# A graph network with a mixture of experts on one core: the second layer's experts change from dense products to tokens sorted into expert queues

## The chip, the core and the metric

The kernel runs on one core of one Trainium2 chip. Its engines each follow their own list of instructions in order: TensorE (PE), VectorE (DVE), ScalarE (ACT), GpSimd (POOL) and SyncE (SP). POOL issues the gathers by index, SP and ACT issue plain transfers. The metric is the device time of the launch in microseconds.

## The reference

There are 12500 nodes of 256 features and 200000 edges sorted by destination, denser at low node numbers. The computation is

```
t  = layernorm(x)
h1 = relu(gcn(t,  W1, b1));  h2 = relu(gcn(h1, W2, b2))
x  = x + h2
t  = layernorm(x);  top two of 8 experts by t @ router_w.T, weights w from the two logits
x  = x + t + sum over the two experts of w * (gelu(t @ w1[e] + b1[e]) @ w2[e] + b2[e])
```

`gcn` multiplies by a 256x256 matrix, gathers the row of each edge's source, weights it and sums it at the edge's destination. All arithmetic is float32. Only two of the eight experts count for a token.

## The kernel before

Nodes are cut into 98 blocks of 128. Edges are cut into 392 groups of 512, each group four tiles of 128 edges. For a group, POOL issues four indirect gathers (L591) that bring one row of 1 KB per edge from a table in DRAM (`ytab`) into `msg`; there are five such buffers (MR = 5), and the gathers of a group wait until PE has finished the group five before it. DVE builds for each tile a 128x96 selection matrix (`selection`, L1387), PE multiplies rows by selection (`group`, `products`, L984), and DVE adds the 96 columns of sums to the accumulator `accbuf` at the group's first node (`add`, L1396). Groups go from the last to the first, so blocks become complete from the high numbers down.

The first layer does this for 325 groups; 67 groups of the most linked nodes are instead done with dense matrices in six phases (rows loaded by SP in `load_rows`, products at L1050). It writes the second layer's table to `ytab` in 98 slots (`store_y2`).

The second layer is one loop of 98 slots and two more to drain. A slot has four groups and the work of one complete block: PE turns the block's sums (L918), DVE adds bias and residual, takes mean and variance, and normalizes (`linear`, `residual`, `moments`, `newton`, `token`); PE turns the token (L951) and computes the router's logits (L959); DVE takes the two largest. In the next slot the same block goes through all eight experts: `hidden` (two by two products of 128x128, L969), gelu on ACT (L728), `project` (two products of 256 columns, L978), and DVE adds the weighted bias (`bias`, L1541) and the weighted product (`share`, L1529). SP loads the block's `x` (`load_x2`, L499) and stores the result (`store_out`, L505). The order on every engine is written out by hand; semaphores carry every hand-over.

Of the kernel before, what the change touches and what calls it, by code (L numbers as in the profile page):

```python
# [12 lines left out]
P = 128  # L13
# [8 lines left out]
MR = 5  # L22
# [53 lines left out]

assert NG1 == NG - GD and 0 < SHORT < NI - 2 and KW <= 512 and NS1 >= NI and GD <= GQ and PIECES * HB == NB and TILES <= HOT
assert NB % 2 == 0 and NG * GE >= NEDGE and FULLC == GC - 1 and R * GT == 16 and NI == NB == YS * (NI // YS) == 2 * NS and NG == NS * SG == GQ * QG and QG == GC
# [23 lines left out]
def build(nc, x, src, dst, ew, gw1, gb1, gw2, gb2, rw, ew1, eb1, ew2, eb2, out):  # L102
# [14 lines left out]
    ptab = nc.dram_tensor("ptab", [1, 1], F32).ap()  # L117

# [10 lines left out]
    resb = sb("resb", [P, 2 * D])  # L129
# [43 lines left out]
    work = sb("work", [P, 11 * D])  # L173
# [38 lines left out]
    loT, hiT, dstT = msgw[:, 0:NT], msgw[:, NT:2 * NT], msgw[:, 2 * NT:3 * NT]  # L212

    NH = NB // 2
    stats = msgw[:, 3 * NT:3 * NT + NH * 6].rearrange("p (b t) -> p b t", t=6)
    minus_mean, square_sum = (msgw[:, 3 * NT + (6 + n) * NH:3 * NT + (7 + n) * NH] for n in range(2))
# [10 lines left out]
    iota = sb("iota", [P, P])  # L227
# [11 lines left out]
    tslot = sb("tslot", [1, 5, NSL], I32)  # L239
# [4 lines left out]
    gw = [sb(f"gw{l}", [P, KD, D]) for l in range(2)]  # L244
    gb = [sb(f"gb{l}", [P, D]) for l in range(2)]
# [3 lines left out]
    b2_s = [*(gw[l][:, k, :] for l in range(2) for k in range(KD)), gb[0], lin, free, sb("b2_last", [P, D])]  # L249
    xS = [sb(f"xS{u}", [P, D]) for u in range(2)]  # L250
    yS = xS
    unread = [t.rearrange("p (k n) -> p k n", k=KD) for t in (xS[1][:, :], b2_s[-1][:, :])]
    h1, h1T = tok, tokS[0]
    res = [resb[:, u * D:(u + 1) * D] for u in range(2)]
    rw_s, b1_r = res[0][0:NEXP, :], res[1][0:NEXP * KD, 0:P]
# [19 lines left out]
    psH = [pb(f"psH{i}") for i in range(2)]  # L275
# [15 lines left out]
    ps_tok, ps_lg = psT[:, 0:D], psT[:, D:D + NEXP]  # L291

# [47 lines left out]
    s_x = [sem(f"s_xin{j}") for j in range(NB // XS)]  # L340
# [18 lines left out]
    s_y1out = [sem(f"s_y1out{i}") for i in range(YS)]  # L359
# [42 lines left out]
    s_out = sem("s_out")  # L402

# [28 lines left out]
    def late(eng, l, body):  # L432
# [10 lines left out]
        with eng.Fori(1, NB // 2) as j:  # L443
            for u in range(2):
                body(Slot(j * 2 + (slots + 1 + u), (slots + 1 + u) % 2, pair=j + (NI // 2 + 1), **places(j * 2 + u)))

    def wait(eng, s, count):
        if not isinstance(count, int):
            eng.wait_ge(s, count)
        elif count > 0:  # L450
            eng.wait_ge(s, count)

# [14 lines left out]
    def _(sp):  # L467
# [52 lines left out]
        for k in range(YS):  # L520
            sp.wait_ge(s_y1out[k], NB // YS * 16)
        for k in range(1, NS1 + 1):
# [4 lines left out]
            store_y2(Slot(k, k % 2, col=slot_word(sp, C1, k)))  # L527
        with sp.If(general(sp) > 0):
# [6 lines left out]
        slots = {}  # L535
        for k in range(1, NI + 3):
            if k <= NI:
                slots[k] = Slot(k, k % 2, row=slot_word(sp, ROW, k))
                load_x2(slots[k])
            if k > 2:  # L540
                store_out(slots.pop(k - 2))
        with sp.If(general(sp) > 0):
# [3 lines left out]
        sp.wait_ge(s_out, NI * 16)  # L546

    @block.gpsimd
    def _(pool):
        pool.memset(ident[:, :], 0.0).then_inc(s_const, 1)  # L550
        pool.iota(iota[:, :], [[1, P]], base=0, channel_multiplier=0, allow_small_or_imprecise_dtypes=True).then_inc(s_const, 1)
# [6 lines left out]
        for t in range(NS):  # L558
# [5 lines left out]
            if 2 * SB <= t < 2 * SB + GC:  # L564
# [3 lines left out]
                          allow_small_or_imprecise_dtypes=True).then_inc(s_iota, 1)  # L568
# [1159 lines left out]
```

## Time and profile before

Three runs took 4111.7, 4113.49 and 4115.15 us, median 4113.49. The profiled execution has a span of 4112.4 us.

| engine | busy us | share | instructions |
|---|---|---|---|
| PE | 3701.8 | 90% | 26207 |
| DVE | 2946.8 | 72% | 10219 |
| POOL | 2786.8 | 68% | 2930 |
| ACT | 816.6 | 20% | 2532 |

The shares are means over stages: a prologue until the first gather at 226 us, the first layer until 1914 us, the second until the end. In 40 slices of the span, PE's digit is 9 from slice 20 on, and POOL's 6 or 7 there, 7 before. POOL's busy time does not hold the short gaps between its gathers.

### The profile page before, as it was taken

Reading aid. Unit: us, or ns where it says so; the run is one execution under the profiler, and the core shown is the slowest. Engines: PE = TensorE matmul, PEld = TensorE weight load, DVE = VectorE, ACT = ScalarE, POOL = GpSimd, SP = SyncE. Lnnn points to the kernel's source line nnn. Section 1 sums busy time; section 2 is a strip of 40 time slices with the busy share of each in tenths; the row PEclk is TensorE's granted clock in tenths of the full one; section 3 lists DMA queues with packets and bytes.
Section 4 is the critical chain, followed back from the end, with each engine's and each line's share of the span. In section 5 each row is a group of like instructions: output and inputs, shape, how many; then the busy total and the mean of one; then the engine's idle time right before and its main releaser. Section 6 shows DMA issues by size and latency. Waiting matters only on the chain.

```text
span 4112.4 us, 80199 instructions
## 1 busy us (share of the span) xinstructions
PE 3701.8 (90%) x26207; PEld 3416.6 (83%) x26208; DVE 2946.8 (72%) x10219; ACT 816.6 (20%) x2532; POOL 2786.8 (68%) x2930
## 2 busy tenths in 40 slices
PE   6868878888888788776999999999999999999999
PEld 6656677777777677665999999999999999999999
DVE  6768838857474745322788888888888888888887
ACT  4400000000010000000222222222222222222222
POOL 3167777777777777776776766666766666666663
PEclk9879989999999999876999999999999999999999
DMA  6243453354545455533333333333333333333332
GB/s 158 93 120 113 120 169 113 114 163 120 160 121 172 117 164 150 172 112 105 114 114 109 111 106 109 110 106 109 110 106 109 110 107 109 110 106 109 109 106 58
DMA packets 273302, 492.68 MB, mean 120 GB/s; under 512 B 61086, under 2 KB 179937, under 8 KB 272884
## 3 DMA queue, kind: packets, MB, share of 16 engines
q0 software_dynamic: 137664, 376.10, 32.4%
q1 hardware_dynamic: 126906, 105.30, 8.4%
q10 hardware_dynamic: 8314, 6.06, 0.6%
q8 instruction: 219, 3.59, 0.4%
q14 instruction: 199, 1.63, 0.1%
HBM read 448.55 MB, written 38.67 MB: 118 GB/s over the span
## 4 chain that ended last, share of the span: by engine, by line
PE 69%; POOL 9%; DVE 9%; issue 6%; DMA 5%; ACT 1%; DVEq 1%; SPq 1%; POOLq 0%; ACTq 0%
PE part L984 20%; PE psH L969 17%; PE psY L978 17%; POOL msg L591 8%; PE psY L1050 3%; DMA work<-ytab 3%; PE psY L1042 3%; PE psH L984 3%; PE psG L934 2%; DVE wbuf L1594 2%; DVE sel L1387 2%; DVE wbuf L1588 1%; DMA ytab<-msg 1%; DVE wbuf L1587 1%; PE psG L915 1%
## 5 line engine op out<-in xcount | busy, mean ns | idle before, releaser
L591 POOL DMA_INDIRECT msg<-ytab,srcT x2868 | 2737.4, 954 | 1184.8 <-issue 787.3
L984 PE MATMUL part<-sel,msg 128*128 128x96 f32 x8880 | 1125.3, 282 | 67.4 <-DMA msg<-ytab,srcT 67.1
L984 PEld LDWEIGHTS part<-sel,msg 128*128 128x128 f32 x8880 | 1105.1, 200 | 86.0 <-DMA msg<-ytab,srcT 41.7
L969 PEld LDWEIGHTS psH<-work,wbuf 128*128 128x128 f32 x6272 | 809.6, 192 | 35.4
L978 PE MATMUL psY<-wbuf,work 128*128 128x256 f32 x3136 | 822.2, 385 | 0.0
L969 PE MATMUL psH<-work,wbuf 128*128 128x128 f32 x6272 | 812.3, 275 | 0.0
L728 ACT ACTIVATE work<-psH,b_s 128x128 f32<-128x128 f32 x1568 | 491.1, 364 | 1408.8 <-PE psH L969 1408.8
L1387 DVE TENSOR_SCALAR sel<-iota,relT,ewT 128x96 f32<-128x96 f32 x2868 | 755.9, 343 | 2.0 <-ACT accbuf L673 1.2
L1396 DVE TENSOR_TENSOR accbuf<-accbuf,part 128x192 f32 x555 | 194.8, 351 | 530.8 <-PE part L984 530.3
L978 PEld LDWEIGHTS psY<-wbuf,work 128*128 128x128 f32 x3136 | 535.7, 191 | 40.6 <-ACT work L728 0.3
L1042 PE MATMUL psY<-wbuf 128*128 128x196 f32 x1072 | 288.8, 374 | 113.7 <-DVE wbuf L1594 77.7
L984 PE MATMUL psH<-sel,msg 128*128 128x96 f32 x2592 | 334.5, 286 | 43.7 <-DMA msg<-ytab,srcT 43.6
L984 PEld LDWEIGHTS psH<-sel,msg 128*128 128x128 f32 x2592 | 325.4, 202 | 51.9 <-DMA msg<-ytab,srcT 50.0
L1529 DVE SCALAR_TENSOR_TENSOR work<-psY,comb,work 128x256 f32<-128x256 f32 x686 | 328.5, 479 | 18.5 <-PE psY L978 6.9
L1042 PEld LDWEIGHTS psY<-wbuf 128*128 128x128 f32 x1072 | 169.5, 196 | 199.7 <-DVE wbuf L1588 154.8
L1594 DVE TENSOR_TENSOR wbuf<-wbuf,psY 128x196 f32 x536 | 196.3, 366 | 93.7 <-PE psY L1042 57.8
L1050 PE MATMUL psY<-wbuf,work 128*128 128x128 f32 x1176 | 182.0, 310 | 76.4 <-DMA work<-ytab 76.2
L1050 PEld LDWEIGHTS psY<-wbuf,work 128*128 128x128 f32 x1176 | 162.5, 216 | 88.4 <-DMA work<-ytab 76.2
L1541 DVE SCALAR_TENSOR_TENSOR work<-gw,comb,work 128x256 f32<-128x256 f32 x392 | 190.2, 485 | 45.6 <-issue 34.2
L708 ACT ACTIVATE accbuf<-psT 128x256 f32 x98 | 37.7, 384 | 871.9 <-PE psT L942 871.9
L1396 DVE TENSOR_TENSOR accbuf<-accbuf,psH 128x192 f32 x162 | 56.7, 350 | 206.1 <-PE psH L984 204.3
L1587 DVE TENSOR_SCALAR wbuf<-iota,work 128x128 f32<-128x128 f32 x536 | 166.4, 310 | 0.0
(250 smaller groups left out, 2810.1 us busy)
## 6 DMA issues: line engine op xcount, KB each, us to landing
msg<-ytab,srcT POOLq DMA_INDIRECT x2868
work<-ytab SPq DMA_DIRECT2D x294, 128.0 KB, 3.0
ytab<-xS SPq DMA_DIRECT2D x99, 128.0 KB, 2.1
ytab<-msg SPq DMA_DIRECT2D x98, 128.0 KB, 1.8
xS<-in_x SPq DMA_DIRECT2D x98, 128.0 KB, 2.6
out<-resb SPq DMA_DIRECT2D x98, 128.0 KB
accbuf<-in_x SPq DMA_DIRECT2D x97, 128.0 KB, 2.9
wbuf<-in_L_ffn_w ACTq DMA_DIRECT2D x2, 2048.0 KB, 15.5
```

What stands on the lines that cost most here:

```text
L591: pool.indirect_dma_start(msg[:, r * GT + j, :], None, ytab[l], bass.IndirectOffsetOnAxis(ap=srcT[:, g * GT + j:g * GT + j + 1].bitcast(U3 ...
L728: g = act.activation(hS[:, e % 2, m, :], psH[e % 2][:, m * P:(m + 1) * P], ACT.Gelu, bias=b1_s[:, e, m:m + 1])
L969: mm = pe.matmul(psH[e % 2][:, m * P:(m + 1) * P], w1_s[:, e, k, m * P:(m + 1) * P], tokS[s.u][:, k, :], start=(k == 0), stop=(k == KD - 1))
L978: mm = pe.matmul(psY[e % 2][:, 0:D], hS[:, e % 2, m, :], w2_s[:, e, m, :], start=(m == 0), stop=(m == KD - 1))
L984: m = pe.matmul(slot[:, h * W:(h + 1) * W], msg[:, tile0 + j, h * P:(h + 1) * P], sel[:, sel0 + j, :], start=(j == 0), stop=(j == GT - 1))
L1042: pe.matmul(psY[b % 2][:, 0:KW], low_s[b % HOT], key_s[b % HOT], start=True, stop=True).then_inc(s_outer, 1)
L1050: m = pe.matmul(psY[k][:, 0:DW], rows_in[j % TB][:, k * P:(k + 1) * P], mat[:, b * DW:(b + 1) * DW], start=b == 0, stop=b == HB - 1)
L1387: t = v.tensor_scalar(sel[:, r * GT + j, :], iota[:, 0:W], relT[:, g * GT + j:g * GT + j + 1], ewT[:, g * GT + j:g * GT + j + 1], ALU.is_e ...
L1396: v.tensor_tensor(to, to, sums[:, 0:KD * W].rearrange("p (k w) -> p k w", k=KD), ALU.add).then_inc(s_added, 1)
L1529: v.scalar_tensor_tensor((front if e < NEXP - 1 else res)[s.u][:, :], psY[e % 2][:, 0:D], comb[s.u][:, e:e + 1], front[s.u][:, :], ALU.mul ...
L1587: v.tensor_scalar(low_s[b % HOT], iota[:, :], low_t[:, t:t + 1], None, ALU.is_equal)
L1594: v.tensor_tensor(to, to, psY[b % 2][:, 0:KW].rearrange("p (h d) -> p h d", d=WT), ALU.add).then_inc(s_mat, 1)
```

## The change

In the second layer each block's tokens are no longer put through all eight experts. For a block, DVE finds each token's two experts, PE counts them with two small products (`rank2`), DVE works out where in its experts' queues each token goes, and builds a 128x256 matrix of zeros and ones (`places2`); PE sorts the tokens with it (`sort2`), and ACT copies 64 columns for each expert to the end of that expert's queue in SBUF, at an offset read from a table (`to_rings`). In each slot two or three experts (`VISITS`; all eight over three slots, and all eight after the last block) take the first 128 columns of their queue through `hidden2`, gelu, and `project2` with the bias as a third product, 270 tiles in all instead of 784; ACT copies the result, SP stores the 128 rows to a table in DRAM (`ytile`), and ACT moves the rest of the queue up. Eleven slots after a block's sorting POOL gathers the two result rows of each of its tokens (`rows_of`, two indirect gathers), DVE adds them, weighted, to the token (`sum2`), and SP stores the block.

Around this: MR falls from 5 to 4 and the space that holds POOL's transfer descriptors to 4096; the first layer's SP queue also fills `ytile` once, in 66 transfers of 512 KB; blocks are taken in fixed order, one a slot; the general path (for inputs that break the bounds) runs after the loop if a queue overflowed. The diff, cut to what runs:

```diff
-MR = 5
+MR = 4
...
+WIN, ROOM, RING = 64, 192, 256
+CAP = 4096
+RE = CAP + P
+FILL, FILLS = 4, NEXP * RE // P // 4
+BEHIND, KEEP = 11, 16
+VISITS = [[(0, 1, 2), (3, 4, 5), (6, 7)][k % 3] for k in range(NI - 3)] + [(0, 1, 2, 3), (4, 5, 6, 7), tuple(range(NEXP))]
+TILES2 = [e for v in VISITS for e in v]
+TAT = [sum(len(v) for v in VISITS[:k]) for k in range(NI + 1)]
...
+def done_by(c):
+    two = [[n for n, x in enumerate(TILES2) if n >= TAT[c - 1] and x == e][0:2][-1] for e in range(NEXP)]
+    return max(two)
...
+    ytile = nc.dram_tensor("ytile", [NEXP * RE, D], F32).ap()
...
+    got = [[new[:, (7 + 2 * u + c) * D:(8 + 2 * u + c) * D] for c in range(2)] for u in range(2)]
...
+                rows = ytile[(k - 1) * FILL * P:k * FILL * P, :].rearrange("(r p) d -> p r d", p=P)
+                sp.dma_start(rows, gb[1][:, :].unsqueeze(1).broadcast_to([P, FILL, D])).then_inc(s_spare, 16)
...
+        def load_x(k):
+            b, n = node_rows(k)
+            wait(sp, s_x2, k - 2)
+            sp.dma_start(xS[k % 2][0:n, :], x[b * P:b * P + n, :]).then_inc(s_xl[k % 2], 16)
+        def store_tile(n, k):
+            e, u = TILES2[n], n % 2
+            if n == TAT[k - 1]:
+                sp.wait_ge(m_ints, k)
+            row = words(sp, tint[0:1, k % 2, 2 * NEXP + e:2 * NEXP + e + 1], 1, 0, NEXP * RE - P)[0]
+            sp.wait_ge(m_yC, n + 1)
+            stored(sp, n - 2)
+            sp.dma_start(ytile[bass.ds(row, P), :], ysb[u]).then_inc(m_ystore[u], 16)
+        def store_sum(c):
+            b, n = node_rows(c)
+            sp.wait_ge(m_sum, c)
+            sp.dma_start(out[b * P:b * P + n, :], got[c % 2][1][0:n, :]).then_inc(m_out[c % 2], 16)
+        load_x(1)
+        for i in range(1, NI + 2):
+            if i < NI:
+                load_x(i + 1)
+            if i > 1:
+                for n in range(TAT[i - 2], TAT[i - 1]):
+                    store_tile(n, i - 1)
+            if i > BEHIND + 1:
+                store_sum(i - BEHIND - 1)
+        for c in range(NI + 1 - BEHIND, NI + 1):
+            store_sum(c)
...
+        def gather(q, g):
+            r = q % MR
+            wait(pool, s_part, q - MR + 1)
+            for j in range(GT):
+                pool.indirect_dma_start(msg[:, r * GT + j, :], None, ytab[q >= NG1], bass.IndirectOffsetOnAxis(
+                    ap=srcT[:, g * GT + j:g * GT + j + 1].bitcast(U32), axis=0)).then_inc(s_msg[r], 16)
...
+        def rows_of(c):
+            u = c % 2
+            pool.wait_ge(m_place, c)
+            stored(pool, done_by(c) + 1)
+            wait(pool, m_out[u], 16 * (uses(c) - 1))
+            for n in range(2):
+                pool.indirect_dma_start(got[u][n], None, ytile, bass.IndirectOffsetOnAxis(
+                    ap=gidx[:, c % KEEP, n:n + 1], axis=0)).then_inc(m_got[u], 16)
+        for i in range(NI):
+            for n in range(CUM2[i], CUM2[i + 1]):
+                gather(NG1 + n, NG - 1 - n)
+                if n == CUM2[i] + 1 and i > BEHIND:
+                    rows_of(i - BEHIND)
+        for c in range(NI - BEHIND, NI + 1):
+            rows_of(c)
...
+        def to_rings(k):
+            act.wait_ge(m_ints, k)
+            begin = words(act, tint[0:1, k % 2, 0:NEXP], NEXP, 0, 2 * P)
+            at_c = words(act, tint[0:1, k % 2, NEXP:2 * NEXP], NEXP, 0, ROOM)
+            act.wait_ge(m_sorted, k)
+            wait(act, m_ring, k - 1)
+            wait(act, m_moved, TAT[k - 1])
+            for e in range(NEXP):
+                t = act.activation(ring[:, e, :, bass.ds(at_c[e], WIN)], psD[:, :, bass.ds(begin[e], WIN)], ACT.Copy)
+            t.then_inc(m_ring, 1)
...
+        def gelu2(n, j):
+            e = TILES2[n]
+            act.wait_ge(m_h, n + 1)
+            wait(act, m_y, n - 1)
+            for m in range(KD):
+                g = act.activation(hidS[n % 2][:, m, :], psH[j % 2][:, m * P:(m + 1) * P], ACT.Gelu, bias=b1_s[:, e, m:m + 1])
+            g.then_inc(m_gelu, 1)
+        def result2(n):
+            act.wait_ge(m_y, n + 1)
+            stored(act, n - 1)
+            act.activation(ysb[n % 2], psY[n % 2][:, 0:D], ACT.Copy).then_inc(m_yC, 1)
+        def move_up(n):
+            e = TILES2[n]
+            act.activation(ring[:, e, :, 0:WIN], ring[:, e, :, P:P + WIN], ACT.Copy).then_inc(m_moved, 1)
...
+        for i in range(1, NI + 2):
+            s, last = i if i <= NI else None, i - 1
+            tiles = range(TAT[last - 1], TAT[last]) if last else []
+            if s:
+                sums2(s)
             if last:
+                to_rings(last)
             if s:
+                token2(s)
+            for j, n in enumerate(tiles[0:2]):
+                gelu2(n, j)
             if s:
+                turned2(s)
+            for n in tiles[0:2]:
+                result2(n)
+                move_up(n)
             if s:
+                tanh2(s)
+            for j, n in enumerate(tiles[2:]):
+                gelu2(n, j)
+                result2(n)
+                move_up(n)
...
+        def rank2(k):
+            pe.wait_ge(m_pairs, k)
+            pe.matmul(ps_rank[:, 0:2 * NEXP], ones, oo[:, :, :].rearrange("p a e -> p (a e)"), start=True, stop=True)
+            pe.matmul(ps_rank[:, 2 * NEXP:3 * NEXP], before, oo[:, 0, :], start=True, stop=True).then_inc(m_rank, 1)
+        def sort2(k):
+            pe.wait_ge(m_place, k)
+            wait(pe, m_gelu, TAT[k - 1])
+            for m in range(KD):
+                t = pe.matmul(psD[:, m, 0:D], tok2[:, m * P:(m + 1) * P], place2, start=True, stop=True)
+            t.then_inc(m_sorted, 1)
+        def hidden2(n, j, k):
+            e = TILES2[n]
+            pe.wait_ge(m_ring, k)
+            if j > 1:
+                pe.wait_ge(m_gelu, n - 1)
+            for m in range(KD):
+                for kk in range(KD):
+                    t = pe.matmul(psH[j % 2][:, m * P:(m + 1) * P], w1_s[:, e, kk, m * P:(m + 1) * P], ring[:, e, kk, 0:P],
+                                  start=(kk == 0), stop=(kk == KD - 1))
+            t.then_inc(m_h, 1)
+        def project2(n):
+            e = TILES2[n]
+            pe.wait_ge(m_gelu, n + 1)
+            wait(pe, m_yC, n - 1)
+            at_p, at_c = e % 4 * 32, e // 4 * D
+            pe.matmul(psY[n % 2][:, 0:D], ones[at_p:at_p + 1, :], b2_r[at_p:at_p + 1, at_c:at_c + D], start=True, stop=False)
+            for m in range(KD):
+                t = pe.matmul(psY[n % 2][:, 0:D], hidS[n % 2][:, m, :], w2_s[:, e, m, :], start=False, stop=(m == KD - 1))
+            t.then_inc(m_y, 1)
+        pe.wait_ge(s_const, 5)
+        pe.wait_ge(s_experts, 32 + NEXP * 16)
         for i in range(NI + 2):
+            s, last = i if 0 < i <= NI else None, i - 1
+            groups = list(range(CUM2[i], CUM2[i + 1])) if i < NI else []
+            tiles = range(TAT[last - 1], TAT[last]) if last > 0 else []
+            if groups:
+                group(1, groups[0])
+            if last > 0:
+                sort2(last)
             if s:
+                lin2(s)
+            if groups:
+                group(1, groups[1])
+            for j, n in enumerate(tiles[0:2]):
+                hidden2(n, j, last)
+            if groups:
+                group(1, groups[2])
             if s:
+                turn_tok2(s)
+            for n in tiles[0:2]:
+                project2(n)
             if s:
+                logits2(s)
+            for j, n in enumerate(tiles[2:3]):
+                hidden2(n, j + 2, last)
+            for n in groups[3:]:
+                group(1, n)
+            for j, n in enumerate(tiles[2:]):
+                project2(n)
+                if j + 3 < len(tiles):
+                    hidden2(n + 1, j + 3, last)
+            if s:
+                rank2(s)
...
+        def linear2(k):
+            b, _ = node_rows(k)
+            v.wait_ge(s_lin[1], k)
+            then(v.scalar_tensor_tensor(x22, ps_lin2, dinv[:, b:b + 1], gb[1][:, :], ALU.mult, ALU.add))
+            v.sem_inc(s_linD[1], 1)
+            v.wait_ge(s_xl[k % 2], uses(k) * 16)
+            then(v.scalar_tensor_tensor(x22, x22, 0.0, xS[k % 2][:, :], ALU.max, ALU.add))
+            v.sem_inc(s_x2, 1)
...
+        def front2(k):
+            b, _ = node_rows(k)
+            v.wait_ge(s_tok, k)
+            v.tensor_tensor(xblock(b), x22.rearrange("p (k n) -> p k n", k=KD), tok2.rearrange("p (k n) -> p k n", k=KD), ALU.add)\
+                .then_inc(s_front, 1)
...
+        def places2(k):
+            v.wait_ge(m_rank, k)
+            then(v.tensor_copy(state[:, 0:3 * NEXP], ps_rank))
+            v.sem_inc(m_rankC, 1)
+            bounds = state[:, NEXP:5 * NEXP].rearrange("p (a e) -> p a e", a=2)[:, :, 0:NEXP]
+            then(v.tensor_tensor(spot[:, :, :], bounds, state[:, RANK].unsqueeze(1).broadcast_to([P, 2, NEXP]), ALU.add))
+            for c in range(2):
+                t = v.tensor_tensor(pairs[:, c, :, :], spot[:, :, :], eq[:, 0, c, :].unsqueeze(1).broadcast_to([P, 2, NEXP]), ALU.mult)
+            then(t)
+            then(v.tensor_reduce(loc[:, :], pairs[:, :, :, :].rearrange("p c w e -> p (c w) e"), axis=AX.X, op=ALU.add))
+            v.tensor_scalar(gidx[:, k % KEEP, :], loc[:, 1:4:2], float(NEXP * RE - P), None, ALU.min)
+            wait(v, m_sorted, k - 1)
+            then(v.tensor_scalar(place2, iota[:, :], loc[:, 0:1], None, ALU.is_equal))
+            v.scalar_tensor_tensor(place2, iota[:, :], loc[:, 2:3], place2, ALU.is_equal, ALU.add).then_inc(m_place, 1)
...
+        def sum2(c):
+            b, _ = node_rows(c)
+            v.wait_ge(m_got[c % 2], uses(c) * 32)
+            first, second = (t.rearrange("p (k n) -> p k n", k=KD) for t in got[c % 2])
+            then(v.scalar_tensor_tensor(first, first, wts2[:, c % KEEP, 0:1], xblock(b), ALU.mult, ALU.add))
+            v.scalar_tensor_tensor(second, second, wts2[:, c % KEEP, 1:2], first, ALU.mult, ALU.add).then_inc(m_sum, 1)
...
+            turn2(0)
             if s:
+                linear2(s)
+                moments2(s)
+                for n in range(3):
+                    newton2(n)
+                norm2(s)
+            turn2(1)
+            if i > BEHIND + 1:
+                sum2(i - BEHIND - 1)
             if s:
+                front2(s)
+            turn2(2)
             if s:
+                router2(s)
+            turn2(3)
             if s:
+                weights2(s)
+                places2(s)
+                counts2(s)
...
-    nc = bacc.Bacc("TRN2", target_bir_lowering=False, num_devices=1)
+    nc = bacc.Bacc("TRN2", target_bir_lowering=False, num_devices=1, dynamic_dma_scratch_size=4096)
```

POOL, in the middle of the second layer. Before (`ytab1` is the second layer's table, `s_part` PE's finished groups):

```order
L591 DMA msg<-ytab1,srcT 128x256 [waits s_part]
L591 DMA msg<-ytab1,srcT 128x256 x3
L591 DMA msg<-ytab1,srcT 128x256 [waits s_part]
L591 DMA msg<-ytab1,srcT 128x256 x3
L591 DMA msg<-ytab1,srcT 128x256 [waits s_part]
L591 DMA msg<-ytab1,srcT 128x256 x3
```

Now, in the same place (`m_out0` and `m_out1` are the stores of finished blocks, `m_place` the sorting, `m_ystore` the tiles' stores):

```order
L724 DMA msg<-ytab1,srcT 128x256 [waits s_part]
L724 DMA msg<-ytab1,srcT 128x256 x3
L752 DMA new<-ytile,gidx 128x256 [waits m_ystore1,m_out1,m_ystore0,m_place]
L752 DMA new<-ytile,gidx 128x256
L724 DMA msg<-ytab1,srcT 128x256 [waits s_part]
L724 DMA msg<-ytab1,srcT 128x256 x3
```

Two gathers per slot stand between the second and the third group's, with three kinds of waits of their own.

PE, one slot in the second layer. Before, from the turn of the sums (`psG<-ident`) on; `psH` and `psY` are the experts' products, `part` the message sums:

```order
L918 MATMUL psG<-ident,work 128x128 x2
L978 MATMUL psY1<-wbuf,work 128x256 x2
L969 MATMUL psH1<-work,wbuf 128x128 x4
L978 MATMUL psY0<-wbuf,work 128x256 x2
L969 MATMUL psH0<-work,wbuf 128x128 x4
L984 MATMUL part1<-sel,msg 128x96 x8
```

Now, a slot with three tiles, from its first two hidden products (`psD<-old,wbuf`) on:

```order
L1351 MATMUL psD<-old,wbuf 128x128 x8
L1209 MATMUL part0<-sel,msg 128x96 x8
L1323 MATMUL psG<-ident,old 128x128 x2
L1360 MATMUL psY1<-new 128x256
L1362 MATMUL psY1<-wbuf,new 128x256 x2
L1360 MATMUL psY0<-new 128x256
L1362 MATMUL psY0<-wbuf,new 128x256 x2
L1329 MATMUL psG<-rwT,old 128x8 x2
L1351 MATMUL psD<-old,wbuf 128x128 x4
L1209 MATMUL part1<-sel,msg 128x96 x8
L1360 MATMUL psY1<-new 128x256
L1362 MATMUL psY1<-wbuf,new 128x256 x2
```

The expert products between the groups have gone from eight pairs to three, and the third tile's output product now follows the slot's last group.

## Rows read from the trace of the kernel before

**Rows 1.** Windows: length; PE, PEld, DVE, ACT, POOL busy us; clock, DMA.

```profile
640.00:860.00 220.00, 185.71 (x1179) 154.54 (x1178) 186.34 (x668) 21.86 (x60) 167.02 (x175) 1.00 0.39 114
1665.00:1840.00 175.00, 128.37 (x733) 115.37 (x732) 58.21 (x210) 14.30 (x39) 132.59 (x140) 0.79 0.47 140
2200.00:3000.00 800.00, 800.00 (x6096) 770.13 (x6096) 665.47 (x2360) 214.15 (x691) 553.79 (x582) 1.00 0.38 108
```

**Rows 2.** Groups by line, 2000 to 3900 us (count | busy us, mean ns | idle before).

```profile
L591 POOL DMA_INDIRECT msg<-ytab,srcT x1387 | 1324.2, 955 | 576.3 <-issue 354.8 <-PE part L984 221.4
L978 PE MATMUL psY<-wbuf,work 128*128 128x256 f32 x2759 | 723.7, 385 | 0.0
L969 PE MATMUL psH<-work,wbuf 128*128 128x128 f32 x5512 | 712.5, 275 | 0.0
```

**Rows 3.** Timeline of SP's queue in layer two (start us, duration us, instruction).

```profile
3022.06 0.35 SPq L505 DMA_DIRECT2D out<-resb  x1
...
3044.04 0.36 SPq L505 DMA_DIRECT2D out<-resb  x1
```

**Rows 4.** POOL's waits, 1910 to 4056 us (total us, times, longest).

```profile
POOL msg L591 <- issue: 404.1, 1320, 0.5
POOL msg L591 <- PE part L984: 240.3, 247, 1.9
```

**Rows 5.** Timeline of POOL where layer two begins.

```profile
1913.97 0.95 POOL L591 DMA_INDIRECT msg<-ytab,srcT  x1 [21.33 <-DMA ytab<-xS]
1915.22 0.95 POOL L591 DMA_INDIRECT msg<-ytab,srcT  x1 [0.30 <-issue]
```

**Rows 6.** Timeline of one slot, all engines, 3000 to 3022 us.

```profile
3003.05 0.38 PE L918 MATMUL psG<-ident,work 128*128 128x128 f32 x2
...
3003.27 1.03 PE L978 MATMUL psY<-wbuf,work 128*128 128x256 f32 x4
3003.42 0.48 DVE L1529 SCALAR_TENSOR_TENSOR work<-psY,comb,work 128x256 f32<-128x256 f32 x1
...
3004.14 1.05 PE L969 MATMUL psH<-work,wbuf 128*128 128x128 f32 x8
...
3006.78 1.92 PE L984 MATMUL part<-sel,msg 128*128 128x96 f32 x16
3006.99 0.63 ACT L728 ACTIVATE work<-psH,b_s 128x128 f32<-128x128 f32 x2 [1.13 <-PE psH L969]
...
3014.26 0.38 ACT L715 ACTIVATE work<-psT 128x256 f32<-128x256 f32 x1 [1.35 <-PE psT L951]
...
3015.82 0.51 PE L959 MATMUL psT<-rwT,work 128*128 128x8 f32 x4
```

**Rows 7.** Chain of waits, 1945 to 1952 us (start us, us, what).

```profile
1947.75 2.69 DMA msg<-ytab,srcT
1950.43 0.04 issue
```

**Rows 8.** DMA issues (count, KB each, median us to landing).

```profile
work<-ytab SPq DMA_DIRECT2D x294, 128.0 KB, 3.0
ytab<-xS SPq DMA_DIRECT2D x99, 128.0 KB, 2.1
...
wbuf<-in_L_ffn_w ACTq DMA_DIRECT2D x2, 2048.0 KB, 15.5
```

**Rows 9.** Timeline of POOL, the last gather.

```profile
4054.69 0.95 POOL L591 DMA_INDIRECT msg<-ytab,srcT  x1 [0.30 <-issue]
```

**Rows 10.** POOL's waits in layer one, 226 to 1892 us.

```profile
POOL msg L591 <- issue: 383.3, 1257, 0.5
...
POOL msg L591 <- PE part L984: 34.9, 28, 4.7
```

**Rows 11.** Timeline of POOL in layer one, 938 to 946 us.

```profile
944.50 0.95 POOL L591 DMA_INDIRECT msg<-ytab,srcT  x1 [3.58 <-PE part L984]
```

**Rows 12.** Instructions on tile msg (min/median/max ns).

```profile
L591 POOL DMA_INDIRECT msg<-ytab,srcT x2868: 940/946/1200, 226.3 to 4054.7; - x192
```

More of the change, by code:

```diff
@@ L534, in _ @@
         sp.wait_ge(s_y2C, NS1)
[L535 to L542, printed above, removed]
+        sp.wait_ge(s_spare, 16 + FILLS * 16)
+        def load_x(k):
[25 more added lines that the diff above has]
+            store_sum(c)
+        for u in range(2):
+            sp.wait_ge(m_out[u], NI // 2 * 16)
+        sp.wait_ge(s_tables, 3)
+        with sp.If(general2(sp) > 0):
+            with sp.Fori(0, NB) as b:
+                sp.wait_ge(s_rT, b + 1)
+                hold(sp)
+                sp.dma_start(xS[0][:, :], ytab[1][bass.ds(b * P, P), :]).then_inc(s_rin, 16)
+            sp.wait_ge(s_rC, NB + 1)
+            sp.sem_inc(s_out, NI * 16)
             further(1)
@@ new lines, in _ @@
+        for k in range(YS):
+            pool.wait_ge(s_y1out[k], XIN + NB // YS * 16)
+        pool.wait_ge(s_y1T, NB)
+        for n in range(NG1):
+            gather(n, NG - 1 - n)
+        with pool.If(general(pool) > 0):
+            further(0)
+            pool.wait_ge(s_y2out, (NS1 + NB) * 16)
+        pool.wait_ge(s_y2out, NS1 * 16)
+        def rows_of(c):
[6 more added lines that the diff above has]
+                    ap=gidx[:, c % KEEP, n:n + 1], axis=0)).then_inc(m_got[u], 16)
@@ L780, in _ @@
             if s:
-                token(s)
-            if last:
-                gelu(last, NEXP - 1)
+                turned2(s)
+            for n in tiles[0:2]:
+                result2(n)
+                move_up(n)
             if s:
-                tanh(s)
-            last = s
-        with act.If(general(act) > 0):
+                tanh2(s)
[3 more added lines that the diff above has]
+                move_up(n)
+        act.wait_ge(s_tables, 3)
@@ L1684, in _ @@
-            if s:
-                start_sum(s)
-            turn(2)
-            if last:
-                share(last, 5, 6)
-            if s:
-                router(s, then)
-            if last:
-                share(last, 6, 6)
-                bias(last, 6, 7)
-                bias(last, 7, 7)
-            turn(3)
-            if s:
-                weights(s, then)
-                then.end()
-            if last:
-                share(last, 7, 8)
-            last = s
-        with v.If(general(v) > 0):
+                weights2(s)
```

436 lines of the change are left out of this document (270 added, 166 removed).

## The prediction

> **What bounds the kernel now.** I read the table of windows first, then the groups by line, the waits of GpSimd (POOL), and short timelines. In the second layer, from about 1914 us to the end, TensorE (PE) is busy for all of every window at full clock, while VectorE (DVE) stands at 83% and POOL's gathers at 69% [rows 1]. The reader should see that this is PE's layer: the dense experts' hidden and output products are its largest groups, 712.5 and 723.7 us of a stretch of 1900 [rows 2], and one turn of the loop, a slot, lasts from one store of `out` to the next, 3022.06 to 3044.04, or 22.0 us [rows 3]. The second engine is close behind. One gather keeps POOL 0.955 us [rows 2], and 1320 gathers of this layer were also preceded by a gap of 404.1/1320 = 0.306 us in which POOL waited for nothing that the profile shows; only 247 waited for PE [rows 4]. So the next gather begins 1.26 us after the last one, as the first two of the layer do (1913.97, 1915.22) [rows 5]. A slot's 16 gathers need 16 x 1.26 = 20.2 us. POOL has 1.8 us of slack in 22.0, and no more.
>
> **The change part by part.**
>
> *PE's work falls.* A slot loses 8 x 4 hidden and 8 x 2 output matmuls. It gains on average 270/98 = 2.75 expert tiles, each a hidden product (1.05 us), an output product (1.03) and a bias product of one matmul with the same 256 columns (half of 1.03), so 2.6 a tile; a sorting product of two 256-column matmuls (1.03) and two tiny rank products (0.4, an estimate from the logits' 0.51) [rows 6]. With four groups at 1.92, two turns at 0.38 and the logits that is 7.7 + 7.2 + 1.0 + 0.4 + 0.8 + 0.5 = 17.6 us instead of 22.0. PE stops being the bound.
>
> *POOL's work grows.* Every token's two result rows come back by two more indirect gathers per block: 196 in all, of the same form (128 rows of 1 KB), so I price them alike. A slot then costs 18 x 1.26 = 22.7 us. That alone is more than the 22.0 that the slot takes now. I see no way for the saved PE time to reach the end: POOL issues every gather in order and has no other queue.
>
> *A new wait in that queue.* The row gathers of block c write the buffer from which the sum of block c-2 is stored (their other waits, for placement and tile stores, are met some four slots earlier). Behind this wait stand groups 2 and 3 of the slot and the next slot's 0 and 1. The store is issued by SP after the slot's tile stores, and with three tiles the last tile comes after group 3 on PE. So there is a loop, and I add it up from the row gathers: two rows 2.52, three more gathers 3.78, the fourth lands 2.69 later [rows 7], group 1.92, turn 0.38, two output products with bias 3.10, logits 0.51, third hidden product 1.05, group 3 1.92, third output product 1.55, ScalarE's copy 0.38 [rows 6], two DMA issues of 0.35 [rows 3]: 20.5 us. The store must land: 2.1 us for a store to DRAM to 3.0 for the slowest 128 KB transfer on this queue [rows 8]. With eight hand-overs of 0.04 (the piece between landing and product at 1950.43) [rows 7] the loop is 22.9 to 23.8; I take 23.35. Two slots in three have three tiles; the third is held by POOL alone. Mean: (2 x 23.35 + 22.7)/3 = 23.1 us.
>
> *Sum of the layer.* It starts at 1914 [rows 5]. The first 12 slots have no row gathers: 12 x 20.2 = 242. The other 86 take 86 x 23.1 = 1987. The last message gather is out at 4143.
>
> *The tail.* Now the end comes 4112.4 - 4054.7 = 57.7 us after the last gather begins [rows 9]. After: the last group, its slot's remaining tiles, ranks and placement some 13 us; block 98's own chain 19 (12.8 from the turn of its sums, 3003.05, to its logits, 3015.82, today [rows 6], and an estimated 6 for routing, ranks, placement); then all eight experts in turn, 8 x (1.05 + 0.63 for gelu + 1.55) = 26 plus sort and eight copies of 0.38, 31; the last store 3; and ten blocks' row gathers, in pairs through two buffers, 5 x (1.26 + 2.69 + 0.96 + 0.35 + 2.1) = 37. Together 103, so the layer ends at 4246.
>
> *The first layer.* Four message buffers instead of five. Here POOL is the pacer already: 1257 gathers wait for nothing, PE's sums are waited for 34.9 us at 28 gathers [rows 10], five of them of about 4 us, as at 944.50 [rows 11]. One group less of lead is 5.0 us more at each such pause: six phases of dense work, +30. If every pause is ridden out, 0; if the small waits grow too, +90. The 66 fills of 512 KB stand in SP's queue ahead of the dense row loads. 2 MB took 15.5 us [rows 8], so a fill holds about 3.9 us; all 66 on the path would be 257 us. I take nothing beyond the 30, since POOL paces here and a late row load must first use up the lead of three groups; without that cover about 16 slots of dense work would pay 60 us.
>
> *Edits I cost at nothing.* The eight ring copies per slot with register offsets (0.38 to 0.63 each, so 3 to 5 us) lie under the wait for group 2; uncovered they would add up to 2 us a slot. The small DVE steps replace 16 steps of 0.48 [rows 6], so DVE ends below its 83%. The longer iota, the two masks, the memsets and nine fewer small table steps lie within 3 us either way. The smaller descriptor space cannot be priced from a row: at worst POOL would wait for each gather to land, 2.69 instead of 1.26, at best nothing; no gather waited on another in the trace, and I take nothing.
> [...]
>
> Total: 4112.4 + (4246 - 4112.4) + 30 = 4276; the profile's span is 1.1 us under the median of the runs, which is noise here. Forecast 4275 us, 3.9% slower.
>
> **Rivals.**
> *POOL alone (inside the forecast's range).* The wait for the store never ends last: 86 x 22.7 and a tail of 85, nothing lost in layer one: 4193.
> *PE's clock falls.* PE will now wait for messages in each slot. [...] At 0.79 the 10.4 us of PE work in the loop become 13.2: 26.1 in three-tile slots, mean 25.0, +163 in the slots and some 15 in the tail: 4450.
> [...]
> *A gather gets dearer.* Durations run from 940 to 1200 ns with a median of 946 [rows 12]. At 1.20 each, 1764 gathers cost 432 us more: about 4700. [...]
> [...]
> *Not slower.* The gather's 0.306 us gap goes, and POOL issues every 0.955 us. Then PE and the chain of one block (sort, statistics, ranks) hold the slot at about 20 us: 1914 + 98 x 20.2 + 95 + 30 = 4019. It decides at (4112 - 30 - 103 - 1914)/1764 = 1.17 us a gather. Against it: the gap stands in both layers alike, with PE busy 84% or 100%.
> *The change does not do what it says.* If a queue overflows, the layer is done again by the general path, over 2000 us more. From the given inputs the fullest block sends 48 tokens to an expert (64 allowed), the longest queue before a block is 95 (192), the largest expert has 3561 rows (4096): no.
>
> **How the numbers follow.** Forecast with POOL alone, 4170 to 4380: 0.70. Clock, up to 4450: 0.16. Larger losses in layer one or dearer gathers: 0.06. Fallback: 0.01. Not slower: 0.07, of it 0.05 faster by over 0.2% (0.2%, some 8 us, is what a measurement of this kernel can tell from no change). The range 4170 to 4450 holds the first two. Slower: 0.93.
>
> **What would show it.** In layer two POOL's gathers stand 1.25 to 1.26 us apart, with a stall before the row gathers that is put down to a store of `out`; the slot is 23 us, PE's share falls to about 77% at a clock near 1.00; the last message gather begins near 4170 and some 100 us follow. Layer two should begin near 1944. I am wrong if gathers come closer than 1.2 us, if the slot is over 24 us with PE's or DVE's chain ending last, or if the clock is near 0.8.

## The result, and the profile after

| | median us | runs | ratio to the kernel before, 95% interval |
|---|---|---|---|
| before | 4113.3 | 4 | 1 |
| after | 4535.1 | 4 | 1.1038 [1.1001, 1.1076] |

The change makes the kernel 10.4% slower. The forecast was 4275, in a range of 4170 to 4450: the direction is as forecast, the size is not, and the time lies above the range. The profiled execution has a span of 4530.7 us; the sum of the prediction was made against such a span and gave 4276, so 255 us are to be explained.

Windows of the kernel after (columns as in [rows 1]): a stretch of the first layer, and the steady part of the second.

```profile
640.00:860.00 220.00, 185.84 (x1171) 154.98 (x1171) 184.34 (x661) 21.81 (x60) 167.00 (x175) 0.99 0.50 149
2200.00:3900.00 1700.00, 1422.88 (x7744) 1217.31 (x7744) 897.57 (x4022) 395.01 (x1494) 1135.74 (x1187) 0.78 0.40 116
```

In the second layer TensorE (PE) stood at 800 of 800 us at a clock of 1.00 before [rows 1]. Now it is busy for 1422.88 of 1700 us, or 84%, but at 0.78. GpSimd (POOL) issued 1187 gathers here; at 18 a slot that is 65.9 slots, so a slot is 1700/65.9 = 25.8 us (forecast 23.1, before 22.0). The first layer's stretch is as it was.

POOL's waits in the slots that have row gathers, 2190 to 4405 us (total us, times, longest), the answer to [rows 4]:

```profile
POOL msg L724 <- issue: 408.8, 1342, 0.3
POOL new L752 <- DMA out<-new: 294.0, 80, 10.1
...
POOL msg L724 <- PE part L1209: 8.2, 27, 0.3
```

The 240.3 us in which POOL waited for PE before have shrunk to 8.2. In their place stand 80 waits for a store of `out`, 3.7 us each on average and 10.1 at most. The gap is still 408.8/1342 = 0.305 us, so a gather costs what it cost.

SP's queue in two slots with three tiles (start us, duration us, instruction; a duration holds the waits between the instructions that it groups), the answer to [rows 3]:

```profile
3036.87 6.81 SPq L652 DMA_DIRECT2D ytile<-new  x3
3043.74 0.42 SPq L657 DMA_DIRECT2D out<-new  x1
...
3062.71 6.79 SPq L652 DMA_DIRECT2D ytile<-new  x3
3069.55 0.47 SPq L657 DMA_DIRECT2D out<-new  x1
```

The store of `out` is the last of a slot, behind the three tile stores. The sum that it stores had been ready for 8.8 us at 3043.74:

```profile
3034.50 0.48 DVE L2013 SCALAR_TENSOR_TENSOR new<-new,wts 128x256 f32<-128x256 f32 x1
```

The chain of waits through one turn of this loop, from one store of `out` to the next (start us, us, what):

```profile
3043.74 2.75 DMA out<-new
...
3046.51 0.04 POOLq L534
3046.56 0.72 issue
3047.28 0.94 POOL new L752
...
3053.68 2.83 DMA msg<-ytab,srcT
3056.51 0.04 issue
3056.56 3.53 PE part L1209 x16
3060.09 0.35 PE psG L1323 x2
...
3065.14 1.76 PE part L1209 x16
3066.91 0.62 PE psY L1360 x2
3067.53 1.08 PE psY L1362 x4
...
3068.63 0.39 ACT new L969
...
3069.17 0.33 SPq L652
...
3069.55 2.75 DMA out<-new
...
3072.37 0.72 issue
```

This is the loop of the prediction, piece by piece: store, row gathers, three message gathers, the fourth landing, group, products, the last group, the third tile, its store, the next store of `out`. From one row gather (3047.28) to the next (3073.09) it takes 25.81 us. That is close to the mean, but turns differ: of the 71 from 2198 to 4029 us, 16 take over 28 us. The row gathers at both ends of one of these, and the PE group that the late messages hold up in it:

```profile
2968.69 0.94 POOL L752 DMA_INDIRECT new<-ytile,gidx  x1 [2.03 <-DMA out<-new]
...
2998.28 0.94 POOL L752 DMA_INDIRECT new<-ytile,gidx  x1 [7.26 <-DMA out<-new]
```

```profile
2977.87 3.35 PE L1209 MATMUL part<-sel,msg 128*128 128x96 f32 x16 [4.92 <-DMA msg<-ytab,srcT]
```

This turn takes 29.59 us. By its chain the products from that group through the slot's last group take 15.1 us (2977.87 to 2993.02); in the turn above they take 10.4 (3056.56 to 3066.91).

One line of the first chain is odd: the group at 3056.56 takes 3.53 us, the one at 3065.14 takes 1.76. PE's timeline shows the same for two other groups and two pairs of products (start us, us, instruction, idle before):

```profile
3007.39 3.73 PE L1209 MATMUL part<-sel,msg 128*128 128x96 f32 x16 [4.89 <-DMA msg<-ytab,srcT]
...
3015.77 2.07 PE L1362 MATMUL psY<-wbuf,new 128*128 128x256 f32 x4
...
3036.84 1.13 PE L1362 MATMUL psY<-wbuf,new 128*128 128x256 f32 x4
...
3039.14 1.92 PE L1209 MATMUL part<-sel,msg 128*128 128x96 f32 x16
```

At 3007.39, after an idle 4.89 us, a group takes 3.73 us, and products 8 us later still take 2.07. At 3036.84 and 3039.14, where no wait precedes, the same work takes 1.13 and 1.92. The granted clock was 0.50 from 3008 to 3022 us and 1.00 from 3034 to 3042.

Layer two's first gather (the answer to [rows 5]), and the end of POOL's timeline (the answer to [rows 9]):

```profile
1945.64 0.94 POOL L724 DMA_INDIRECT msg<-ytab,srcT  x1 [18.40 <-DMA ytab<-xS]
```

```profile
4409.64 0.94 POOL L724 DMA_INDIRECT msg<-ytab,srcT  x1 [0.30 <-issue]
...
4486.48 0.94 POOL L752 DMA_INDIRECT new<-ytile,gidx  x1 [30.83 <-DMA out<-new]
```

Layer two begins 31.7 us later than before. Its last message gather is at 4409.64, and 121 us follow, 44 of them from 4486.48 on, where the row gathers of the last ten blocks begin.

### The profile page after: what moved, and what is told of

It reads as the page before. It is cut to its first block, busy times and chain, and to the rows that moved or that the text cites. A ratio compares the mean times of both kernels' runs of the same rounds, so it can differ in the third digit from the quotient of the medians.

```text
span 4530.7 us, 70283 instructions
## 1 busy us (share of the span) xinstructions
PE 3653.3 (81%) x21363; PEld 3144.7 (69%) x21364; DVE 2483.3 (55%) x9841; ACT 837.1 (18%) x2926; POOL 2976.5 (66%) x3128
## 4 chain that ended last, share of the span: by engine, by line
PE 37%; POOL 25%; DMA 15%; issue 13%; DVE 7%; ACT 2%; SPq 1%; DVEq 1%; POOLq 0%; ACTq 0%
POOL msg L724 21%; PE part L1209 12%; PE psY L1362 7%; DMA msg<-ytab,srcT 6%; PE psY L1360 4%; DMA old<-ytab 4%; DMA out<-new 4%; PE psY L1276 3%; POOL new L752 3%; PE psY L1268 2%; PE psD L1209 2%; PE psD L1351 2%; PE psG L1159 2%; DVE wbuf L1869 1%; DVE sel L1662 1%
## 5 line engine op out<-in xcount | busy, mean ns | idle before, releaser
L1209 PE MATMUL part<-sel,msg 128*128 128x96 f32 x8880 | 1367.9, 319 | 436.5 <-DMA msg<-ytab,srcT 435.7
L1209 PEld LDWEIGHTS part<-sel,msg 128*128 128x128 f32 x8880 | 1311.8, 233 | 474.3 <-DMA msg<-ytab,srcT 434.8
L1362 PE MATMUL psY<-wbuf,new 128*128 128x256 f32 x1080 | 396.9, 502 | 0.0
L1209 PE MATMUL psD<-sel,msg 128*128 128x96 f32 x2592 | 333.7, 285 | 32.9 <-DMA msg<-ytab,srcT 32.8
L1209 PEld LDWEIGHTS psD<-sel,msg 128*128 128x128 f32 x2592 | 326.4, 203 | 39.2 <-DMA msg<-ytab,srcT 37.4
L1362 PEld LDWEIGHTS psY<-wbuf,new 128*128 128x128 f32 x1080 | 231.1, 237 | 147.2 <-issue 120.7
L1351 PE MATMUL psD<-old,wbuf 128*128 128x128 f32 x2160 | 309.2, 298 | 10.1 <-ACT old L946 10.1
L1351 PEld LDWEIGHTS psD<-old,wbuf 128*128 128x128 f32 x2160 | 284.4, 210 | 16.2 <-ACT old L946 15.7
L1360 PE MATMUL psY<-new 1*128 1x256 f32 x540 | 238.9, 530 | 6.7 <-ACT new L963 6.4
L1863 DVE TENSOR_SCALAR wbuf<-wbuf,old,ewT 128x196 f32<-128x196 f32 x536 | 206.8, 386 | 0.0
```

The lines of the kernel that those rows point to most:

```text
L1209: m = pe.matmul(slot[:, h * W:(h + 1) * W], msg[:, tile0 + j, h * P:(h + 1) * P], sel[:, sel0 + j, :], start=(j == 0), stop=(j == GT - 1))
L1351: t = pe.matmul(psH[j % 2][:, m * P:(m + 1) * P], w1_s[:, e, kk, m * P:(m + 1) * P], ring[:, e, kk, 0:P], start=(kk == 0), stop=(kk == KD ...
L1360: pe.matmul(psY[n % 2][:, 0:D], ones[at_p:at_p + 1, :], b2_r[at_p:at_p + 1, at_c:at_c + D], start=True, stop=False)
L1362: t = pe.matmul(psY[n % 2][:, 0:D], hidS[n % 2][:, m, :], w2_s[:, e, m, :], start=False, stop=(m == KD - 1))
L1863: v.tensor_scalar(key_s[b % HOT], iota_k, key_t[c][:, t:t + 1], ewT[:, t:t + 1], ALU.is_equal, ALU.mult).then_inc(s_hot, 1)
```

## The experiments

**The order of the stores.** My theory was that the store's place in SP's queue makes the loop, and that PE's waits in it bring the low clock.

```diff
+            if i > BEHIND + 1:
+                store_sum(i - BEHIND - 1)
             if i > 1:
                 for n in range(TAT[i - 2], TAT[i - 1]):
                     store_tile(n, i - 1)
-            if i > BEHIND + 1:
-                store_sum(i - BEHIND - 1)
```

> The changed kernel with one edit: in SP's queue the store of a finished block stands ahead of the slot's two or three tile stores instead of behind them. Theory A (the slot is the loop through the store of out): the store goes out some 13 us earlier, GpSimd's row gathers wait for no store (358 us of such waits become under 20), its 18 gathers at 1.25 pace the slot at 22.5 instead of 25.9; 86 x 3.4 = 290 us less, total about 4240 (4200 to 4280). TensorE then needs 17.6 of 22.5 us and waits in short pieces, so its granted clock in the slots rises from 0.78 to 0.9 or more. Rival B (the low clock is a cause of its own): the clock stays at 0.78, TensorE needs 17.6/0.78 = 22.6 us plus its waits, the slot stays at 24 or more, total 4370 or more.

Measured: 4264.6 us, 1.0380 [1.0363, 1.0398]; 271 us less than after. SP's queue, POOL's waits in layer two and the window:

```profile
3024.55 0.34 SPq L657 DMA_DIRECT2D out<-new  x1
3028.55 6.79 SPq L652 DMA_DIRECT2D ytile<-new  x3
```

```profile
POOL msg L724 <- issue: 468.8, 1539, 0.3
...
POOL new L752 <- DMA out<-new: 58.2, 5, 36.2
```

```profile
2200.00:3900.00 1700.00, 1501.84 (x8740) 1281.82 (x8738) 1015.78 (x4533) 443.92 (x1686) 1290.55 (x1345) 0.84 0.45 131
```

The store now goes out ahead of the tiles. Row gathers wait for a store five times, all of them after the last message gather; the 58.2 us that this makes are more than the 20 expected, but in the slots there is no such wait. 1345 gathers at 18 a slot make 74.7 slots of 22.75 us: POOL alone. The time and the slot came as theory A said. The clock did not: 0.84 is neither the 0.9 of A nor the 0.78 of B. It costs next to nothing here, as the run with both edits below shows, since PE's 1501.84/74.7 = 20.1 us a slot still fit into POOL's 22.75.

**The clock by itself.** The loop stays; PE gets work to do where it waited, eight products a slot whose results are overwritten.

```diff
             for j, n in enumerate(tiles[0:2]):
                 hidden2(n, j, last)
+            if tiles:
+                wait(pe, m_yC, tiles[0] - 1)
+                for _ in range(8):
+                    pe.matmul(psY[tiles[0] % 2][:, 0:D], ones, w2_s[:, 0, 0, :], start=True, stop=True)
```

> The changed kernel with eight extra 256-column products a slot (8 x 0.43 = 3.4 us at full clock), results overwritten, on TensorE ahead of the group whose messages come late, so that TensorE is busy while it waits; the loop through the store is untouched. Theory A (the loop costs 24.2 us at full clock, and the half clock after TensorE's 4.8 us waits costs the other 1.7): clock in the slots from 0.78 to 0.93 or more, slot 24.2 to 24.5, total about 4400 (4370 to 4440). Rival B (the clock falls for another reason, or does not decide): clock unchanged, the eight products take 4 to 7 us of a loop that has no room for them at half clock, total 4535 or more.

Measured: 4398.0 us, 1.0703 [1.0643, 1.0763]: 137 us gained by adding eight products a slot. The window:

```profile
2200.00:3900.00 1700.00, 1514.50 (x9383) 1304.05 (x9381) 959.83 (x4282) 424.18 (x1596) 1202.89 (x1259) 0.94 0.42 123
```

The clock is 0.94 and the slot 1700/(1259/18) = 24.3 us, as theory A said; rival B falls. Of 75 turns from row gather to row gather (2206 to 4029 us) 3 take over 28 us, where 16 of 71 did before the edit.

**Both edits.**

> Both edits: the store of out ahead of the tile stores, and the eight extra products a slot. Theory A: GpSimd paces at 18 x 1.25 = 22.5 us a slot and TensorE, with 17.6 + 3.4 = 21.0 us of work at full clock, is hidden; total within 20 us of the first edit alone, about 4230. If the clock is what the first edit leaves open, this one is 50 us or more under the first edit alone. If TensorE at 21.0 of 22.5 has become the bound, it is 30 us or more over it.

Measured: 4270.4 us, 1.0388 [1.0371, 1.0406], 6 us over the first edit alone and 128 under the second.

```profile
2200.00:3900.00 1700.00, 1569.79 (x9994) 1358.53 (x9993) 1030.62 (x4573) 451.65 (x1702) 1291.17 (x1343) 0.96 0.45 132
```

The clock is 0.96, the slot 22.8 us. Where POOL paces, 0.84 or 0.96 makes no difference to the time.

In three of these kernels the clock goes with how long PE waits at a time. Its waits for messages from 2200 to 3900 us (total us, times, longest), in the kernel after, with the store first, and with the eight products:

```profile
PE part L1209 <- DMA msg<-ytab,srcT: 259.8, 82, 5.9
```

```profile
PE part L1209 <- DMA msg<-ytab,srcT: 168.2, 78, 4.4
```

```profile
PE part L1209 <- DMA msg<-ytab,srcT: 168.1, 106, 3.5
```

The mean wait is 259.8/82 = 3.2 us at a clock of 0.78, 168.2/78 = 2.2 at 0.84, and 168.1/106 = 1.6 at 0.94.

**The row gathers.** What do they cost when no slot waits for a store? This kernel leaves out the experts' part of the result: the two row gathers of a block go, and the weighted sums take the token itself in place of the rows, so what it returns is not the reference's. Sorting, queues, tiles and tile stores stay, and the store of `out` stands first. The edit, but for the lines of the sums and the stores:

```diff
-            pool.wait_ge(m_place, c)
-            stored(pool, done_by(c) + 1)
-            wait(pool, m_out[u], 16 * (uses(c) - 1))
-            for n in range(2):
-                pool.indirect_dma_start(got[u][n], None, ytile, bass.IndirectOffsetOnAxis(
-                    ap=gidx[:, c % KEEP, n:n + 1], axis=0)).then_inc(m_got[u], 16)
```

> As the changed kernel with the store of out ahead, but GpSimd's 196 gathers of result rows are left out, and the experts' part with them: the two weighted sums take the token itself in place of the rows. All else (sorting, queues, tiles, tile stores) stays. Theory A (GpSimd paces; the row gathers cost what 18 of them instead of 16 take): slot from 22.76 to 16 x 1.265 = 20.2, last message gather at 1943 + 98 x 20.2 = 3923, total 3980 to 4020, that is faster than the kernel before. Rival (TensorE at a clock of 0.84 or less, or the chain of one block, holds the slot): slot 21.5 or more, total 4110 or more.

Measured: 4034.1 us, 0.9792 [0.9755, 0.9829]. First and last message gather of layer two on POOL, PE's waits for messages, and the window:

```profile
1956.89 0.94 POOL L724 DMA_INDIRECT msg<-ytab,srcT  x1 [18.49 <-DMA ytab<-xS]
...
3942.19 0.94 POOL L724 DMA_INDIRECT msg<-ytab,srcT  x1 [0.30 <-issue]
```

```profile
PE part L1203 <- DMA msg<-ytab,srcT: 177.1, 134, 3.3
```

```profile
2200.00:3900.00 1700.00, 1499.33 (x9842) 1295.60 (x9843) 1148.43 (x5117) 502.91 (x1901) 1291.33 (x1342) 0.94 0.47 135
```

The 1568 gathers stand (3942.19 - 1956.89)/1567 = 1.267 us apart, so the slot is 20.3, as theory A said. The total is 14 us over its range; in the profiled execution layer two began at 1957 and not at 1943, for which no run here shows a reason. PE works 1499.33/83.9 = 17.9 us a slot. So PE's saving is real: without the way back the kernel would be some 2% faster. The 196 row gathers take 4264.6 - 4034.1 = 230 us, more than that.

**Layer one: the fourth buffer.** The prediction had put its 30 us down to four message buffers instead of five. The kernel before, with four (the space of the fifth stays taken, so that nothing else moves):

```diff
-MR = 5
+MR = 4
...
-    msg = sb("msg", [P, MR * GT, D])
+    msg = sb("msg", [P, (MR + 1) * GT, D])
```

> The kernel before with four message buffers instead of five and nothing else. Theory A (the buffers alone make layer one 31.7 us longer, 1945.6 against 1914.0 at the first gather of layer two): layer two begins near 1944 (1938 to 1950), and layer two itself, bound by TensorE, stays at 2198 us; total 4140 to 4150. Rival (the 66 fills of 512 KB on SP's queue and the memory cost it): layer two begins within 5 us of 1914, total within 8 us of 4113. If layer two needs the fifth buffer too, the total is 4170 or more.

Measured: 4116.8 us, 1.0018 [1.0005, 1.0031]. Layer two's first gather:

```profile
1911.82 0.94 POOL L591 DMA_INDIRECT msg<-ytab,srcT  x1 [16.93 <-DMA ytab<-xS]
```

My theory falls: layer two begins at 1911.8, no later than before. The buffer costs 0.2%, at most 0.3% by the interval.

**Layer one: the fills.** The kernel before, with all five buffers and the fills:

```diff
             store_y2(Slot(k, k % 2, col=slot_word(sp, C1, k)))
+            if k <= 66:
...
+                rows = ytile[(k - 1) * 4 * P:k * 4 * P, :].rearrange("(r p) d -> p r d", p=P)
+                sp.dma_start(rows, gb[1][:, :].unsqueeze(1).broadcast_to([P, 4, D])).then_inc(s_spare, 16)
```

> The kernel before, five message buffers, with the 66 fills of 512 KB to a table that nothing reads added on SP's queue where the changed kernel has them. Theory F in its simple form (the fills alone): layer two begins at 1935 to 1947 instead of 1914, total 4135 to 4147. Rival (a fill costs only where the fifth buffer is gone too, since that is the lead that hid late rows): layer two begins at 1925 or earlier, total under 4125.

Measured: 4142.1 us, 1.0070 [1.0050, 1.0090], or 27.6 us. Layer two's first gather, and PE's waits in layer one for dense rows, first with the fills and then in the kernel before without them:

```profile
1953.81 0.94 POOL L598 DMA_INDIRECT msg<-ytab,srcT  x1 [17.08 <-DMA ytab<-xS]
```

```profile
PE psY L1057 <- DMA work<-ytab: 105.1, 46, 6.6
```

```profile
PE psY L1050 <- DMA work<-ytab: 76.2, 48, 3.0
```

PE waits 29 us more for the rows, up to 6.6 us at a time instead of 3.0. The profiled execution is the slowest of the six, 11 us over their median, and its 1953.8 lies over the range expected; the total lies inside. POOL waits longer as well: its waits for PE's sums in layer one rise from 42.9 us to 87.9, so its lead does not cover the late rows. The fills alone, with five buffers, cost about what the changed kernel loses here.

And in the changed kernel, store of `out` first, the fills moved to slots that load no rows:

```diff
-            if k <= FILLS:
...
-                rows = ytile[(k - 1) * FILL * P:k * FILL * P, :].rearrange("(r p) d -> p r d", p=P)
+            free = [*range(1, 17), *range(23, 40)]
+            for n in range(2 * free.index(k), 2 * free.index(k) + 2) if k in free else []:
+                rows = ytile[n * FILL * P:(n + 1) * FILL * P, :].rearrange("(r p) d -> p r d", p=P)
```

> The changed kernel with the store of out ahead of the tile stores, and the 66 fills of 512 KB moved to slots of layer one in which no dense rows are loaded (two each in slots 1 to 16 and 23 to 39). Theory F (four buffers alone cost layer one nothing, as the kernel before with four showed; it is the fills between the dense row loads that cost it 30 us): layer two begins at 1912 to 1922 instead of 1943, total 4230 to 4245 against 4264.6. Rival (the fills' traffic as such, or the smaller descriptor space): layer two still begins near 1943, total within 8 us of 4264.6.

Measured: 4238.8 us, 1.0302 [1.0275, 1.0329], 26 us less than without the move. Layer two's first gather, and PE's waits in layer one for dense rows:

```profile
1921.15 0.94 POOL L725 DMA_INDIRECT msg<-ytab,srcT  x1 [15.66 <-DMA ytab<-xS]
```

```profile
PE psY L1277 <- DMA old<-ytab: 80.8, 44, 3.7
```

So it is where the fills stand, not their traffic: the same 66 transfers, two a slot in slots without dense rows, leave layer two only 7 us late (1921.15 against 1913.97).

**The descriptor space.**

```diff
-    nc = bacc.Bacc("TRN2", target_bir_lowering=False, num_devices=1)
+    nc = bacc.Bacc("TRN2", target_bir_lowering=False, num_devices=1, dynamic_dma_scratch_size=4096)
```

> The kernel before with 4096 bytes of descriptor space for GpSimd's transfers and nothing else. Theory: no gather waits for another, the gap stays 0.30 us and a gather 0.955, total within 8 us of 4112. Rival (the smaller space makes gathers wait): more gaps put down to earlier gathers, both layers longer, total 4130 or more.

Measured: 4114.1 us, 1.0006 [0.9990, 1.0022]. POOL's gaps in layer two:

```profile
POOL msg L591 <- issue: 425.0, 1395, 0.3
```

425.0/1395 is 0.305 us, as before. No wait of POOL in this run is put down to an earlier gather. The smaller space costs nothing that this run could show.

## Why the prediction missed

The runs make a ladder of medians. The kernel before is 4114.5; the fills add 27.6 (4142.1); dispatch without the way back saves 108.0 (4034.1); the row gathers add 230.5 (4264.6); the order of the two kinds of stores adds 270.6 (4535.1). Of the last, keeping PE busy gives back 137.1. The rungs come from three sets of runs, in which the kernel before had medians of 4113.3, 4111.5 and 4114.5.

- *PE's work falls to 17.6 us a slot.* Right: 17.9 with the row gathers left out, at a clock of 0.94.
- *POOL at 18 gathers needs 22.7 a slot and alone makes the kernel slower.* Right: 22.75 to 22.8 wherever no store is waited for, and 4264.6 then. The estimate of the rival "POOL alone" was 4193; the 71 us more are 35 of tail (120 us instead of 85), 29 of layer one (1943 instead of 1914), and a slot longer by somewhat under 0.1.
- *The wait for the store of out closes a loop.* Right in its place, piece for piece. Wrong in size: 23.35 was forecast for three tiles, the chain shows 25.81. Of the 2.46, 1.6 is the group at half clock (3.53 for 1.92; the granted clock was 0.50 from 3057 to 3060). 0.72 is POOL's: after a wait for the store, 0.72 us pass before the gather starts (3046.56), against 0.30 in its usual gap, and the sum had nothing for it. The store's landing, 2.75, lay inside the bounds of 2.1 to 3.0. The products behind the late group, from the turn to the third tile's output (3060.09 to 3068.61, the last group among them), took 8.52; the prediction's pieces make 8.51. The run with eight extra products shows the weight of this: at a clock of 0.94, near full speed, the slot was still 24.3 and not the forecast's 23.1. Over 86 slots that is 103 us, so this term of the sum was too small even without the clock.
- *PE's clock stays at full speed.* This is the step that failed, beside the size of the loop: the forecast's loop has every product at full speed. The kernel before has both cases: 0.79 from 1665 to 1840 us, at which the rival of the falling clock is priced, and 1.00 from 640 to 860, where POOL issued 175 gathers in 220 us, one in 1.26 [rows 1]. The prediction took the second as the likelier model, with 0.70 against 0.16. But PE's waits in the two stretches of the kernel before are not alike (total us, times, longest; first 1665 to 1840 us, then 640 to 860):

```profile
PE psH L984 <- DMA msg<-ytab,srcT: 22.0, 11, 3.0
PE part L984 <- DMA msg<-ytab,srcT: 17.3, 8, 5.1
```

```profile
PE psY L1042 <- DVE wbuf L1594: 21.4, 45, 0.7
```

In the second PE waits for no messages at all, and never over 0.7 us. The loop that the prediction had just added up leaves PE idle for some 5 us of a three-tile slot's 23.35 (its work is 17.6 on average, 18.3 with three tiles), and the wait is for messages, since POOL stands still for the store while PE runs out of them. That is the 0.79 stretch's pattern. The trace shows such waits of up to 5.9 us. The clock was 0.78. In part of the slots PE ran at half speed from the late group to the third tile's first products (as from 2977.87: the granted clock was 0.51 from 2978 to 2990). Keeping PE busy gave back 137 us. The rival's price, 4450, was short by 85: its slot was 25.0 where 25.8 was measured, 69 us over 86 slots. It held two-tile slots for POOL's alone, at 22.7; these turns took 23.9 on average.
- *Sum of the layer.* From the first gather of layer two to the last, 2464 us instead of 2229: 235 of the 255 us missed. The tail took 121 instead of 103: 18. The start of layer two, 31.7 later instead of 30, is the rest.
- *Layer one loses 30 us to the fourth buffer; fills cost nothing.* Right in sum by luck, wrong in cause. The buffer costs nothing measurable at the start of layer two, the fills cost 27.6. The prediction had the price of the uncovered fills, 60 us at 16 slots of dense work, and trusted a lead of three groups to cover it. POOL had waited for PE at the pauses of the dense work already before [rows 10, 11], so there the lead was probably spent; how much of it was left was not measured.
- *A dearer gather, the gap that goes, the fallback.* None of it: gathers 1.25 to 1.27 apart.

So the kernel after, with 82 waits for messages of 3.2 us each, had a clock of 0.78, and the 1.00 between 640 and 860 us before comes from a stretch without such waits. The kernel without row gathers waits for messages more often (134 times against 82) but 1.3 us at a time, at a clock of 0.94: there, short waits hardly lowered it.

The 270.6 us of the store's order divide about in half. Keeping PE busy gives back 137.1 with the loop as it stands; moving the store then gives another 127.6 (4398.0 to 4270.4). The halves are not exact: the eight products may themselves lengthen the loop a little and do not bring the clock to 1.00, so the clock's share can be larger. No version that computes the reference beats the kernel before: with the store first and the fills moved, 4238.8 is POOL's 18 gathers a slot and the tail. A way back for the rows that does not use POOL was not tried.

## What to carry to other kernels

Where a change takes work from one engine, add up first what it gives to the engine next in line: here 4.4 us a slot were saved on PE, and 2.5 given to POOL, which had 1.8. When a store releases a buffer, issue it as soon as its data is ready, ahead of stores that come later in the slot; the order of two lines was worth 6% of the time. And when a wait stops one engine for microseconds, price the work behind it on PE at the lower clock as well, if PE runs dry meanwhile: here a group took 3.73 us after an idle 4.89 us, at a granted clock of 0.50, and 1.92 with no wait before it, at 1.00.

## What the runs showed of the hardware

Eight useless products a slot (3.62 us at a granted clock of 1.00, at 3007.86 in their profile) made the kernel 137 us faster: they stood where PE would have waited, and the granted clock rose from 0.78 to 0.94. A gather that waited for a store started 0.72 us after the release in the turns shown, against the usual gap of 0.30. With 512 KB transfers ahead of 128 KB loads in the same queue PE's longest wait for these was 6.6 us instead of 3.0; with the 66 transfers in slots without such loads it was 3.7.
